# Graph attention layer: the score step turned round (src rows, K and V first), a ring of four gathered slots a side

## What was changed

A step of TensorE becomes K, the turn of the head sums of the step before, V, the transpose of the next src rows, Q, and the transpose of the next dst rows. The chain of small operations for the inverse deviations (`variances`, `root`, `inverse_root`) takes the src rows of group q together with the dst rows of group q - 1. GpSimd gathers src before dst. The rings have four slots a side. In SBUF two slots of each side lie ahead of the weights, and two behind them. The products of a step and their head sums move: head sums come one step later on VectorE, and so do the copy and the store of the scores. The first warming matmuls are 34 instead of 70, the second set 30 instead of 18. The softmax during the score stage starts a step later.

```diff
-XG = 3
+XG = 4
...
-    slots = {(n, r): sb(f"a_x{n}{r}", [P, GT, D]) for r in (1, 2, 0) for n in ("d", "s")}
-    xg = [[slots[n, r] for r in range(XG)] for n in ("d", "s")]
+    ends = [(EG - XG + n) % XG for n in range(XG)]
+    slots = {(n, r): sb(f"a_x{n}{r}", [P, GT, D]) for r in ends[:2] for n in ("d", "s")}
     idx = sb("a_idx", [P, EG * 2 * GT], i32)
     w_hi = [sb(f"a_w{n}_hi", [P, KD, D], f32r) for n in "qkv"]
     w_lo = [sb(f"a_w{n}_lo", [P, KD, D], f32r) for n in "qkv"]
+    slots.update({(n, r): sb(f"a_x{n}{r}", [P, GT, D]) for r in ends[2:] for n in ("d", "s")})
...
-    WARM, IDLE = 70, 18
+    WARM, IDLE = 34, 30
...
+    def chain_of(side, g):
+        return g if side == 1 else g + 1
...
-                    side, j = n // GT, n % GT
+                    side, j = 1 - n // GT, n % GT
...
VectorE:
-            for s in range(FIRST, EG):
...
-                elif s < AHEAD:
-                    products(s)
-                    low_part(s + 1, 0)
-                    head_sums(s)
-                    statistics(s + 2, (1,))
-                    low_part(s + 1, 1)
-                    inverse_root(s + 2)
-                    statistics(s + 3, (0,))
...
+            statistics(1, 0)
+            variances(0)
+            inverse_root(0)
+            for s in range(-1, EG):
+                head_sums(s - 1)
+                low_part(s, 0)
+                statistics(0, s + 1)
+                if s == -1:
+                    low_part(0, 1)
+                statistics(1, s + 2)
+                variances(s + 2)
+                inverse_root(s + 2)
+                if s >= 0:
+                    low_part(s + 1, 1)
...
+                products(s)
...
ScalarE:
+            root(0)
+            for s in range(-1, EG):
...
+                high_part(s, 0)
+                normalise(s + 1, 1, (0, 1))
                 key_copy(s, 0)
...
+                normalise(s + 1, 1, (2, 3))
                 key_copy(s, 1)
...
+                score_copy(s - 1)
...
                 value_copies(s)
+                if s >= 0:
+                    root(s + 2)
                 high_part(s + 1, 1)
...
+                normalise(s + 1, 0, (0, 1, 2, 3))
...
TensorE:
             def transpose(g, side):
...
                 pe.wait_ge(h_done[side], g + 1)
-                if side == 1:
-                    pe.wait_ge(lo_done[0], KD * g + KD)
+                if side == 0:
+                    pe.wait_ge(lo_done[1], KD * g + KD)
                 elif g >= 1:
-                    pe.wait_ge(lo_done[1], KD * g)
+                    pe.wait_ge(lo_done[0], KD * g)
...
+            transpose(0, 1)
+            for s in range(EG):
+                pe.wait_ge(lo_done[1], KD * s + KD)
+                if s >= 1:
+                    pe.wait_ge(v_out, KD * s)
+                    pe.wait_ge(k_out, 2 * s)
+                for j in range(edge_blocks(s)):
+                    ins = rows_by(K[:, j, :], 1, 1, j)
...
+                head_rows(s - 1)
+                if s == 0:
+                    warm(IDLE)
+                    transpose(0, 0)
+                features_by(V[0], 2, 1, 0, edge_blocks(s) * P).then_inc(v_done, 1)
+                pe.wait_ge(k_out, 2 * s + 1)
+                features_by(V[1], 2, 1, 1, edge_blocks(s) * P).then_inc(v_done, 1)
+                transpose(s + 1, 1)
+                pe.wait_ge(lo_done[0], KD * s + KD)
+                if s >= 1:
+                    pe.wait_ge(prod_done, 2 * s)
...
+                for j in range(edge_blocks(s)):
+                    ins = rows_by(Q[:, j, :], 0, 0, j)
...
+                transpose(s + 1, 0)
```

More of the change, by code:

```diff
@@ L78, in score_stage @@
     w_lo = [sb(f"a_w{n}_lo", [P, KD, D], f32r) for n in "qkv"]
+    slots.update({(n, r): sb(f"a_x{n}{r}", [P, GT, D]) for r in ends[2:] for n in ("d", "s")})
+    xg = [[slots[n, r] for r in range(XG)] for n in ("d", "s")]
     cols, score = kept.cols, kept.score
@@ L112, in score_stage, with parts @@
     cols_done = sem("a_cols_done")
-    WARM, IDLE = 70, 18
-    FIRST, AHEAD = -2, 24
+    WARM, IDLE = 34, 30
     def there(g):
         return 0 <= g < EG
+    def chain_of(side, g):
+        return g if side == 1 else g + 1
+    def parts(q):
+        return slice(0 if q >= 1 else 1, 2 if q < EG else 1)
     def programs(messages):
@@ L167, in gpsimd @@
                         pool.wait_ge(h_done[side], g + 1 - XG)
-                    at = g * 2 * GT + n
+                    at = g * 2 * GT + side * GT + j
                     nc.gpsimd.indirect_dma_start(
@@ L180, in vector, with statistics @@
                     .then_inc(w_split, 1)
-            def statistics(g, sides):
+            rows_counted, sets_counted = [0], [0]
+            def statistics(side, g):
                 if not there(g):
                     return
[L185 to L190, removed]
-                    return
[L192 to L209, removed]
+                r, nb = chain_of(side, g) % 4, edge_blocks(g)
@@ new lines, in statistics @@
+                dve.wait_ge(gathered[side][g % XG], 16 * (GT * (g // XG) + nb))
+                for j in range(nb):
+                    nc.vector.bn_stats(stats[:, r, side, j, :], xg[side][g % XG][:, j, :]).then_inc(stats_done, 1)
+                for j in range(nb):
+                    dve.wait_ge(stats_done, rows_counted[0] + j + 1)
+                    ins = nc.vector.bn_aggr(mv[:, r, side, j, :], stats[:, r, side, j, :])
+                ins.then_inc(mv_done, 1)
+                rows_counted[0] += nb
@@ new lines, in statistics, with variances, inverse_root @@
+                sets_counted[0] += 1
+            def variances(q):
+                if 0 <= q <= EG:
+                    dve.wait_ge(mv_done, sets_counted[0])
+                    at = parts(q)
+                    nc.vector.tensor_scalar(veps[:, q % 4, at], mv[:, q % 4, at, :, 1], LN_EPS, None, ALU.add).then_inc(veps_done, 1)
+            def inverse_root(q):
+                if not 0 <= q <= EG:
+                    return
+                r, at = q % 4, parts(q)
+                dve.wait_ge(std_done, q + 1)
+                nc.vector.reciprocal(rstd[:, r, at], std[:, r, at]).then_inc(guess_done, 1)
+                dve.wait_ge(guess_done, q + 1)
+                nc.vector.tensor_tensor(square[:, r, at], rstd[:, r, at], rstd[:, r, at], ALU.mult).then_inc(square_done, 1)
+                dve.wait_ge(square_done, q + 1)
+                nc.vector.scalar_tensor_tensor(square[:, r, at], square[:, r, at], -0.5, veps[:, r, at], ALU.mult, ALU.mult)\
@@ L210, in inverse_root @@
                     .then_inc(slope_done, 1)
-                dve.wait_ge(slope_done, g + 1)
-                nc.vector.scalar_tensor_tensor(rstd[:, r], square[:, r], 1.5, rstd[:, r], ALU.add, ALU.mult)\
+                dve.wait_ge(slope_done, q + 1)
+                nc.vector.scalar_tensor_tensor(rstd[:, r, at], square[:, r, at], 1.5, rstd[:, r, at], ALU.add, ALU.mult)\
                     .then_inc(rstd_done, 1)
-                dve.wait_ge(rstd_done, g + 1)
-                nc.vector.scalar_tensor_tensor(nmr[:, r], mv[:, r, :, :, 0], -1.0, rstd[:, r], ALU.mult, ALU.mult)\
+                dve.wait_ge(rstd_done, q + 1)
@@ L216, in inverse_root @@
+                nc.vector.scalar_tensor_tensor(nmr[:, r, at], mv[:, r, at, :, 0], -1.0, rstd[:, r, at], ALU.mult, ALU.mult)\
                     .then_inc(nmr_done, 1)
@@ L244, in low_part @@
                                             ALU.subtract).then_inc(lo_done[side], 1)
-            for s in range(FIRST, EG):
[L247 to L253, removed]
-                    low_part(0, 1)
-                    inverse_root(1)
-                    statistics(2, (0,))
-                elif s < AHEAD:
-                    products(s)
-                    low_part(s + 1, 0)
-                    head_sums(s)
-                    statistics(s + 2, (1,))
+            statistics(1, 0)
[6 more added lines that the diff above has]
+                if s == -1:
+                    low_part(0, 1)
+                statistics(1, s + 2)
+                variances(s + 2)
+                inverse_root(s + 2)
+                if s >= 0:
                     low_part(s + 1, 1)
-                    inverse_root(s + 2)
-                    statistics(s + 3, (0,))
-                elif s == EG - 1:
+                if s == EG - 1:
                     messages.first_messages(dve)
-                    products(s)
+                products(s)
+                if s == EG - 1:
                     head_sums(s)
                     messages.first_totals(dve)
[L270 to L275, removed]
-                    low_part(s + 1, 1)
                 if s in (3, 4):
@@ L308, in value_copies, with root @@
                         nc.scalar.copy(vt[:, c, bass.ds(s * GR, w)], V[c][:, 0:w]).then_inc(v_out, 1)
[L310 to L313, removed]
+            def root(q):
+                if 0 <= q <= EG:
+                    act.wait_ge(veps_done, q + 1)
```

(56 more changed lines are left out.)

## What the kernel has to compute

```python
N, E, H, D = 50000, 12500, 8, 32            # 256 features
h = relu(layernorm(x))                       # no scale, no shift
Q, K, V = [(h @ W).reshape(N, H, D) for W in (Wq, Wk, Wv)]
scores = einsum('ehd,ehd->eh', Q[dst], K[src]) * D ** -0.5
w = segment_softmax(scores, dst)             # dst is sorted
out = zeros((N, H, D)).at[dst].add(V[src] * w[:, :, None])
out = layernorm(h + out.reshape(N, 256) @ Wo + bo, g1, b1)
out = layernorm(out + gelu(out @ w1 + fb1) @ w2 + fb2, g2, b2)
return x + out
```

## Baseline

| | |
|---|---|
| median of 3 runs | 1768.03 us (1757.43 to 2972.07) |
| the profiled execution, its time and its span | 1762.35 us, 1760.5 us |
| busy share of PE, DVE, ACT, POOL | 93%, 86%, 75%, 72% |
| score stage | 0 to about 393 us |
| node stage, steady from about 540 us on | 1203 of 1220 us with PE busy |
| normalisation of 128 rows, ACT L333, mean | 595 ns |
| copy of a high part, ACT L301, mean | 590 ns, two a side |
| low part of a side, DVE L243 | 686 ns, two a side |
| PE from 20 to 48 us | single instructions with 1 to 2.5 us of "issue" between them |

### Profiler output for the unedited kernel

How to read it: one execution, slowest core, us unless ns; L and a number is a source line. 1 busy time by engine, 2 the same in 40 slices (tenths; PEclk the granted TensorE clock), 3 DMA queues, 4 the chain that set the end, 5 groups by cost and what they waited for, 6 DMA issues and landing times.

```text
span 1760.5 us, 31098 instructions
## 1 busy us (share of the span) xinstructions
PE 1643.8 (93%) x10401; PEld 1458.7 (83%) x10401; DVE 1513.4 (86%) x4615; ACT 1320.0 (75%) x2419; POOL 1268.1 (72%) x1281
## 2 busy tenths in 40 slices
PE   3888888799888999999999999999999999999997
PEld 2776877686666989999899899899899998998997
DVE  1566767578772999999999999999999999999997
ACT  1455657565444888888888888888888888888884
POOL 7356555406666788888888888888888888888883
PEclk7889989899898999999999999999999999999999
DMA  5479657614425677777777777777777777777761
GB/s 172 151 262 336 224 174 282 241 31 131 141 99 125 142 172 168 182 175 168 180 175 172 176 174 178 172 172 177 176 166 184 176 168 179 176 173 176 173 138 67
DMA packets 95280, 303.91 MB, mean 173 GB/s; under 512 B 16236, under 2 KB 21834, under 8 KB 95120
## 3 DMA queue, kind: packets, MB, share of 16 engines
q0 software_dynamic: 42336, 138.54, 38.8%
q1 hardware_dynamic: 52784, 163.38, 26.6%
HBM read 134.61 MB, written 118.53 MB: 144 GB/s over the span
## 4 chain that ended last, share of the span: by engine, by line
PE 85%; issue 6%; DVE 4%; ACT 3%; DMA 1%; another core or an unknown queue 0%; SPq 0%; DVEq 0%; POOL 0%; POOLq 0%; ACTq 0%
PE banks L941 31%; PE banks L930 31%; PE banks L381 7%; PE banks L916 5%; PE banks L887 3%; PE banks L403 3%; PE banks L389 2%; PE banks L373 1%; DVE c_total L799 1%; ACT a_hs L333 1%; DMA vt<-agg_scratch 1%; PE banks L874 1%; DVE c_msg L787 1%; PE banks L881 0%
## 5 line engine op out<-in xcount | busy, mean ns | idle before, releaser
L941 PE MATMUL banks<-d_w_hi,d_act_hi 128*128 128x256 f32 x1564 | 454.1, 290 | 0.0
L941 PE MATMUL banks<-d_w_hi,d_act_lo 128*128 128x256 f32 x1564 | 436.7, 279 | 0.0
L941 PE MATMUL banks<-d_w_lo,d_act_hi 128*128 128x256 f32 x1564 | 436.0, 279 | 0.0
L1148 ACT ACTIVATE vt<-vt,d_zx_nmr,d_zx_rstd 128x256 f32<-128x256 f32 x391 | 223.1, 595 | 138.9 <-POOL d_zx_nmr L1267 138.9
L930 PE MATMUL banks<-d_zt_hi,d_w_hi 128*128 128x512 f32 (+1 forms) x784 | 310.1, 396 | 2.2 <-DVE d_zt_lo L1023 2.2
L930 PE MATMUL banks<-d_zt_lo,d_w_hi 128*128 128x512 f32 (+1 forms) x784 | 310.4, 396 | 0.0
L930 PE MATMUL banks<-d_zt_hi,d_w_lo 128*128 128x512 f32 (+1 forms) x784 | 310.2, 396 | 0.0
L941 PEld LDWEIGHTS banks<-d_w_hi,d_act_lo 128*128 128x128 f32 x1564 | 294.6, 188 | 0.0
L941 PEld LDWEIGHTS banks<-d_w_hi,d_act_hi 128*128 128x128 f32 x1564 | 294.4, 188 | 0.0
L941 PEld LDWEIGHTS banks<-d_w_lo,d_act_hi 128*128 128x128 f32 x1564 | 294.0, 188 | 0.0
L1249 POOL TENSOR_TENSOR vt<-vt,d_g_row 128x1024 f32<-128x1024 f32 x98 | 287.2, 2931 | 2.9 <-ACT vt L1148 2.9
(11 more groups left out here) (169 smaller groups left out, 3686.7 us busy)
## 6 DMA issues: line engine op xcount, KB each, us to landing
agg_scratch<-vt SPq DMA_DIRECT2D x100, 512.0 KB
vt<-in_x SPq DMA_DIRECT2D x97, 512.0 KB
vt<-agg_scratch POOLq DMA_DIRECT2D x97, 512.0 KB, 5.5
vt<-vt POOLq DMA_DIRECT2D x97, 512.0 KB, 7.5
out<-vt SPq DMA_DIRECT2D x97, 512.0 KB, 2.9
a_xd<-in_x,a_idx POOLq DMA_INDIRECT x98
a_xs<-in_x,a_idx POOLq DMA_INDIRECT x98
score_scratch<-a_score SPq DMA_DIRECT2D x98, 4.0 KB
```

The lines of the kernel that those rows point to most:

```text
L941: ins = nc.tensor.matmul(Y[s % 2][:, j, :], a[:, c, j * P:(j + 1) * P], w[:, c, :], start=False, stop=(c == KF - 1 and w is w2_lo), skip_g ...
L1148: ins = nc.scalar.activation(zn[gz % 2][:, j, :], z[gz % ZR][:, j, :], ACT.Identity, bias=zx_nmr[:, at % NR, 0, j:j + 1], scale=zx_rstd[:, ...
```

## Timing with the edit

New time over old: 1.0152, so slower.

The change makes the kernel slower: 1792.17 us (median of 10 runs, 1781.71 to 1800.61) against 1767.34 us, a ratio of 1.0152 with a 95% interval of 1.0117 to 1.0187. The run of 2972.07 us is not among those compared.

A forecast was written before the change was run, and what follows sets the result against it. It took no engine as full in the score stage, most loss being TensorE standing before matmuls. Saving 0.8 us a step, 20 us in 25 steps, and about 5 at the start took 1762 to about 1738 us, range 1714 to 1760.

The forecast's parts named there:

- part of the loss is order: Score stage: src transposed last leaves only Q before K, TensorE waits 1.49 us; turning the order saves 0.8 us a step.
- some 0.7 us of wait a step: At the dst transpose in the score stage: about 3.5 us against Q's 2.84, replacing about 1.5 us in many steps.
- the four normalisations: On ScalarE after src's high part: 4 x 0.595 us that the dst transpose waits for, within about 3.5 us.
- the stretches of 19 us: Score-stage steps of 19.41 us, eight of them lost while fill transfers are issued; left in the forecast unchanged.
- the fourth slot: Gather ring: lifts GpSimd's wait, which is hardly on the chain; worth next to nothing.
- K first: Start of the score stage: K begun after four gathers instead of eight may give about 5 us.
- the slow stretch: TensorE's slow stretch at the start, from 20 to 48 us, probably stays.
- the stage's time reaches the end nearly whole: Message and node stages keep the same instructions, so what the score stage, the first 393 us, saves reaches the end.
- The other side that I named: Gathers a step further ahead meet fill bursts: three or four more 8 us stretches, 1770 us; slower by over 2% 0.04.

## Review

### Why the prediction was wrong

The main cause: while GpSimd issues indexed gathers, TensorE runs slowly in most steps and its results come late, in both orders. The turned order meets more of that, and neither order is quicker once the gathers are out of the way. With the gathers replaced by plain transfers the kernel before took 1671.75 us and the changed one 1675.05, 3.3 us apart; with the gathers they took 1767.34 and 1792.17. With gathers about them, the old order did five of 20 steps in 10.9 us and the new one none (12.5 at best).

- That part of the loss is order: this step failed. I took most of the 38.0 us that TensorE stood at K, 1.49 us of it in the chain that I looked at, for the price of transposing src last, and counted on getting it back. Only 6.5 us of it, in 5 waits, stood ahead of K; 31.5 stood between the matmuls of one product, where the program waits for nothing. And the 1.49 us were a late result of TensorE seen at K: the src transposes ended at 220.47 by its rows, and ScalarE got at them at 222.95. With plain transfers the old order has no such wait: its steps take 10.9 us, as quick as the new order's. There was nothing in the order to win.
- That some 0.7 us of wait a step come in its place, at the dst transpose: the size held only without gathers (9.7 us in 22 waits, 0.44 each). With them it was 46.2 us in 20 waits, 2.3 each. The src transpose now has only Q between it and the dst transpose, which needs the same banks. When V's result is 3 us late, as in the step looked at, the whole chain behind it is, and TensorE stands. That the four normalisations were the weight in this chain, as I had it, was wrong too: with the dst rows normalised early the kernel took 1800.10 us, and the wait had moved to the low part of src.
- That the stretches of 19 us go with the transfers that fill the aggregate table: wrong. With the whole fill done before the first gather the two kernels still lay 25.8 us apart (1901.52 and 1927.32), with steps of 14.2 and 15.1 us (14.3 and 15.5 with the fill). With the fill in place and no indexed gathers, steps took 10.9 us.
- That the fourth slot does next to nothing: not borne out, though the slot alone was never run. The ring of four with src gathered first and two slots of each side behind the weights, put into the kernel before alone, cost 48.7 us (1815.90 against 1767.20). The order alone cost 32.4 us (1799.56), and both together 24.8. I read the ring by what GpSimd waits for and not by when it then issues: with four slots its first unbroken run of gathers ends 4.7 us later (last issue at 47.31 us against 42.64), and step 1 begins 4.3 us later.
- That K first gives 5 us at the start: it did not. From 20 to 50 us TensorE was busy for 1.33 us (7.84 before), with a granted clock of 0.50 (0.54); in the changed kernel with plain transfers it was busy for 26.01. I expected the slow stretch to stay, but did not see that it, too, was the gathers'.
- That the stage's time reaches the end nearly whole was right: 21.5 us lost by the last head sums, 24.4 us in the span. The other side that I named, gathers in the way of other traffic, pointed to the right transfers, but not through the fill or through three or four more long stretches: most steps lost 3 to 6 us against 10.9, and the time was 1792 us, not 1770.

TensorE's rows understate this. In one step of the changed kernel V ended at 342.40 by them, and ScalarE was let go for its copy at 345.45; in a quick step the copy began 0.04 us after the row's end. The Trainium skill, Perfetto Trace Analysis, "Summary: the profiler window per engine type", has TensorE's reported end as an estimate and the passing on of semaphores as hidden; the trace agrees that a row's end need not be when the result is there, here by 3 us.

What stays open: how an indexed gather reaches TensorE. What matters is the indexed form, or the scattered rows that come with it, not the number of transfers, their pieces or their bytes: as many plain transfers of 128 neighbouring rows gave 1678.92 us. The path was not found. The transfers of 16 KB that the profile calls instruction do not point to it: up to 400 us their median time was 1.0 us in the changed kernel, with gathers and with as many plain transfers. Open too is why some steps with eight gathers run at 10.9 us and others at 19, and why the two parts of the change together cost less than either alone.

### What to carry to other kernels

When a stage is slow and no engine is full, look for a run of quick steps and ask what is missing in them; here the last steps, after the gathers, ran at 10.9 us, and that was in the trace of the kernel before. Before taking a total of waits for the price of an order, see where they stand: 31.5 of 38.0 us stood inside a product. Before reordering work around a wait, replace the suspected traffic by a harmless kind of the same size: here that took 99 us off the kernel before (1671.75 against 1770.70 on the same chip), and the order won nothing. A wait on a late result moves with the order, so undoing it in one place only shows it in another.

### What the runs showed of the hardware

Indexed gathers of 128 rows, issued by GpSimd into buffers that TensorE never reads, slowed TensorE: 1089 matmuls in 220 us with 115 gathers, 1526 with 136 plain transfers of the same size and at more GB/s (304 against 223). The granted clock over that stretch was 0.89 with them and 1.00 without.

The slowing reaches matmuls that need nothing of the gathers. The kernel before begins with 70 warming matmuls on the weights. The first 64 took 10.53 us, from 9.76 us on, though gathers were being issued; the other six, from 20.82 us on, came one every 1.4 to 2.1 us. GpSimd issued the last gather of that run at 42.64 us, and the 18 warming matmuls of the second set took 4.68:

```profile
25.75 0.37 PE L373 MATMUL banks<-a_wq_hi 128*128 128x256 f32 x1 [1.56 <-issue]
27.87 0.37 PE L373 MATMUL banks<-a_wq_hi 128*128 128x256 f32 x1 [1.74 <-issue]
47.53 4.68 PE L373 MATMUL banks<-a_wq_hi 128*128 128x256 f32 x18 [0.34 <-issue]
```

The Trainium skill, SBUF — State Buffer, "SBUF: two separate sides", says that engine ports and DMA ports are apart, so that "A DMA cannot be slowed by a compute op, and vice versa." For plain transfers these runs agree (10.9 us a step at 304 GB/s). With indexed gathers TensorE was slowed; the runs do not show whether that was at the ports, so they neither bear the sentence out there nor speak against it.
